# Score matmuls in the two row halves of the array, and the split of the maxima moved to GpSimd

**Trace summary.** The page is one execution under the profiler, slowest core; times in us unless marked ns, Lnnn a source line. Parts: engine busy times, 40 slices in busy tenths (PEclk is TensorE's granted clock), DMA queues, the critical chain, the costliest instruction groups (busy, mean ns, idle before and its releaser), DMA issues. The chain is left out here.

```text
span 5107.3 us, 109896 instructions
## 1 busy us (share of the span) xinstructions
PE 4566.1 (89%) x35272; PEld 2458.4 (48%) x35780; DVE 3444.5 (67%) x6196; ACT 2879.8 (56%) x5320; POOL 194.2 (4%) x446
## 2 busy tenths in 40 slices
PE   3879999999999997999967899999999966996999
PEld 1523333333333335888845233333333324665998
DVE  6567777777777774555564888888888868774322
ACT  3636666666666674333335577777777752442554
POOL 3000000000000000000000000000000000000000
PEclk8979999999999997999978899999999988996999
DMA  5922111211221111000029212122221203111000
GB/s 182 283 70 51 45 44 45 51 45 45 45 50 46 39 35 50 1 0 0 0 63 302 55 42 47 41 49 45 46 47 41 47 28 120 41 40 50 1 0 17
DMA packets 272463, 286.87 MB, mean 56 GB/s; under 512 B 24612, under 2 KB 212728, under 8 KB 271224
## 3 DMA queue, kind: packets, MB, share of 16 engines
q1 hardware_dynamic: 272216, 283.20, 21.5%
HBM read 173.62 MB, written 108.31 MB: 55 GB/s over the span
## 5 line engine op out<-in xcount | busy, mean ns | idle before, releaser
L831 ACT ACTIVATE arenaA<-psum 128x512 f32<-128x512 f32 (+2 forms) x3840 | 2081.3, 581 | 1055.5 <-PE psum L739 846.6
L862 DVE TENSOR_REDUCE mp<-psum 128x1 f32<-128x802 f32 x2048 | 2004.3, 990 | 549.7 <-PE psum L699 532.3
L699 PE MATMUL psum<-kst,arenaA 128*128 128x401 bf16 x4096 | 1069.9, 344 | 76.9 <-DMA kss<-ks_d 24.7
L739 PE MATMUL psum<-arenaA,kst 128*128 128x512 bf16 (+1 forms) x2947 | 1065.0, 388 | 60.9 <-issue 55.3
L757 PE MATMUL psum<-arenaA,arenaB 128*32 128x256 f32 x13312 | 1071.2, 394 | 13.3 <-ACT osb L841 7.6
L739 PEld LDWEIGHTS psum<-arenaA,kst 128*128 128x128 bf16 (+1 forms) x3328 | 292.0, 99 | 776.9 <-ACT arenaA L831 609.3
L699 PEld LDWEIGHTS psum<-kst,arenaA 128*128 128x128 bf16 x4096 | 402.3, 99 | 411.2 <-issue 63.4
L1242 PEld LDWEIGHTS psum<-arenaA,arenaB 128*128 128x128 f32 x4096 | 537.1, 191 | 45.4 <-ACT arenaB L1301 1.6
L1242 PE MATMUL psum<-arenaA,arenaB 128*128 (+1 forms) x4096 | 540.7, 275 | 0.9 <-ACT arenaB L1301 0.8
L757 PEld LDWEIGHTS psum<-arenaA,arenaB 128*32 128x32 f32 x13312 | 262.9, 108 | 572.4 <-issue 426.7
L1367 DVE SCALAR_TENSOR_TENSOR arenaB<-psum,stat,arenaB 128x512 f32<-128x512 f32 x256 | 191.7, 749 | 281.5 <-ACT arenaB L1296 273.3
(11 more groups left out here) (168 smaller groups left out, 4214.0 us busy)
## 6 DMA issues: line engine op xcount, KB each, us to landing
kx_d<-arenaB SPq DMA_DIRECT2D x96, 400.2 KB
kst<-kx_d SPq DMA_DIRECT2D x256, 150.1 KB
kst<-kx_d SPq DMA_DIRECT2D x256, 100.1 KB
vx_d<-arenaB SPq DMA_DIRECT2D x32, 768.0 KB
arenaB<-vx_d SPq DMA_DIRECT2D x32, 768.0 KB
arenaA<-qx_d SPq DMA_DIRECT2D x256, 51.0 KB
arenaA<-qs_d SPq DMA_DIRECT2D x256, 51.0 KB
arenaB<-in_ctxT SPq DMA_DIRECT2D x32, 400.2 KB, 5.3
```

Source lines behind the costliest of these rows:

```text
L699: last = pe.matmul(psum[:, bk + m, 0:SC], qst[:, g, hp, e, qt * P:(qt + 1) * P], kst[:, g, hp, k0:k0 + SC], start=True, stop=True)
L739: last = pe.matmul(ps, kst[:, g, hp, t * P:t * P + m], qst[:, g, hp, :, :], start=True, stop=True)
L831: act.activation(p_ring[0:m, grp % 4, 2 * hp:2 * hp + 2, 0:n], psum[0:m, 4 + idx_c % 2, 0:2 * n].rearrange("p (e q) -> p e q", e=2), ACT.E ...
L862: dve.tensor_reduce(mp[:, g % 2, half, qt, je:je + 1], psum[:, bk:bk + 2, 0:SC], AX.XY, ALU.max)\
```

**Starting point.**

- time, median of 3 runs: 5109.12 us (5107.27 to 5116.19)
- span of the profiled execution: 5107.3 us
- TensorE matmul (PE) busy: 4566.1 us, 89%
- TensorE weight load (PEld) busy: 2458.4 us, 48%
- VectorE (DVE) busy: 3444.5 us, 67%
- ScalarE (ACT) busy: 2879.8 us, 56%
- GpSimd (POOL) busy: 194.2 us, 4%
- T matmuls of the cross scores, 128x512: 388 ns mean
- S matmuls of the cross scores, 128x401: 344 ns mean, x4096
- VectorE maxima over 802 columns: 990 ns mean, x2048

**Computes.**

```python
x = x + L0_xattn(layernorm(x), ctx)        # stage a: causal self-attention + cross-attention
x = x + L0_ffn(layernorm(x))               # stage b: gated mixture of 8 experts, top 2
x = x + L1_xattn(layernorm(x), ctx, ctx)   # stage c: cross-attention alone
x = x + L1_ffn(layernorm(x))               # stages d and e: causal self-attention with RoPE, then experts
...
att = softmax(where(causal, q @ k.T * scale, -inf))     # 256 x 256 per head
attc = softmax(qc @ kc.T * scale)                       # 256 x 1601 per head, ctx is 16 x 1601 x 64
y = att @ v + attc @ vc                                 # stage a: both; stage c: attc alone
```

**Patch.** T and S matmuls take one head's 64 partitions, so one row half of the array. A T unit now holds two head pairs of the same half (two matmuls of 256 columns in place of one of 512), and the S unit behind it is chosen from the other half; their matmuls are issued in alternation. The query tiles have no zeros any more and are half as large. The causal mask is added by two matmuls over 64 rows where one over 128 rows did it. VectorE reduces with a negation and combines the maxima with a minimum; the four operations that split them into three bf16 parts run on GpSimd, which waits between them.

```diff
--- before.py
+++ after.py
...
-        qst, qss = (arenaA[:, lo:lo + 2048].bitcast(BF16).rearrange("p (g j e n) -> p g j e n", g=QUADS, j=2, e=2)
+        qst, qss = (arenaA[:, lo:lo + 1024].bitcast(BF16).rearrange("p (g j n) -> p g j n", g=QUADS, j=2)
                     for lo in (4096, 6144))
...
+        def s_plan(c):
+            order, at = [], {(True, 0): 0, (True, 1): 0, (False, 0): 0, (False, 1): 0}
+            k = 0
+            for i in range(c.NT):
+                while k < (i + 1) * c.NS // c.NT:
+                    e, own = 1 - i % 2, k >= 16 * c.cross
+                    if at[(own, e)] == (2 if own else 8):
+                        e = 1 - e
+                    r = at[(own, e)]
+                    at[(own, e)] += 1
+                    order.append((e, r, None, None) if own else (e, r // 4, r // 2 % 2, r % 2))
+                    k += 1
+            return order
+
+        def s_part(c, k):
+
+            return c.s_order[k]
+
+            def s_half(b, g, k, m):
 
                 idx_c = g * c.NS + k
-                if k == 0:
+                if k == 0 and m == 0:
                     pe.wait_ge(s.kq_loaded[g], lin(b, 16 * c.nkq, 16 * c.nkq))
-                if not (isinstance(b, int) and b == 0 and idx_c < 2):
+                if m == 0 and not (isinstance(b, int) and b == 0 and idx_c < 2):
                     pe.wait_ge(s.s_free, lin(b, QUADS * c.NS, idx_c - 1))
                 bk = 2 * (idx_c % 2)
-                if c.cross and k < 16:
-                    j, qt, half = k // 4, k // 2 % 2, k % 2
-                    e, hp = j % 2, j // 2
-                    for m in range(2):
-                        k0 = SSTART[2 * half + m]
-                        last = pe.matmul(psum[:, bk + m, 0:SC], qst[:, g, hp, e, qt * P:(qt + 1) * P],
-                                         kst[:, g, hp, k0:k0 + SC], start=True, stop=True)
+                e, hp, qt, half = s_part(c, k)
+                rows, half64 = slice(64 * e, 64 * e + ROWS), slice(64 * e, 64 * e + 64)
+                ps = psum[:, bk, :]
+                if half is not None:
+                    k0 = SSTART[2 * half + m]
+                    last = pe.matmul(psum[:, bk + m, 0:SC], qst[rows, g, hp, qt * P:(qt + 1) * P],
+                                     kst[rows, g, hp, k0:k0 + SC], start=True, stop=True)
+                elif m == 0:
+                    pe.matmul(ps[:, 0:P], qss[rows, g, hp, 0:P], kss[rows, g, hp, 0:P], start=True, stop=False,
+                              skip_group_check=True)
+                    for h in range(2):
+                        pe.matmul(ps[:, 0:P], sel64[half64, h, :], mask_qk[half64, h, :], start=False, stop=(h == 1),
+                                  skip_group_check=True)
                 else:
-                    j = k - 16 * c.cross
-                    e, hp = j % 2, j // 2
-                    ps = psum[:, bk, :]
-                    pe.matmul(ps[:, 0:P], qss[:, g, hp, e, 0:P], kss[:, g, hp, 0:P], start=True, stop=False,
+                    pe.matmul(ps[:, P:3 * P], qss[rows, g, hp, P:T], kss[rows, g, hp, :], start=True, stop=False,
                               skip_group_check=True)
-                    pe.matmul(ps[:, 0:P], ident16[:, :], mask_qk[:, :], start=False, stop=True, skip_group_check=True)
-                    pe.matmul(ps[:, P:3 * P], qss[:, g, hp, e, P:T], kss[:, g, hp, :], start=True, stop=False,
-                              skip_group_check=True)
-                    last = pe.matmul(ps[:, 2 * P:3 * P], ident16[:, :], mask_qk[:, :], start=False, stop=True,
-                                     skip_group_check=True)
-                last.then_inc(s.s_filled, 1)
-
-            def t_unit(b, g, u, hp):
-
-
-                idx_c = g * c.NT + 2 * u + hp
-                if u == 0 and hp == 0:
+                    for h in range(2):
+                        last = pe.matmul(ps[:, 2 * P:3 * P], sel64[half64, h, :], mask_qk[half64, h, :], start=False,
+                                         stop=(h == 1), skip_group_check=True)
+                if m:
+                    last.then_inc(s.s_filled, 1)
+
+            def t_half(b, g, u, e, hp):
+
+                idx_c = g * c.NT + 2 * u + e
+                if u == 0 and e == 0 and hp == 0:
...
                 own, t, m, n = seg(c, u)
-                ps = psum[0:m, 4 + idx_c % 2, 0:2 * n].rearrange("p (e q) -> p e q", e=2)
+                half64 = slice(64 * e, 64 * e + 64)
+                ps = psum[0:m, 4 + idx_c % 2, 0:2 * n].rearrange("p (j q) -> p j q", j=2)
                 if own is not None:
-                    pe.matmul(ps, kss[:, g, hp, own * P:(own + 1) * P], qss[:, g, hp, :, own * P:T], start=True, stop=False,
-                              skip_group_check=True)
-                    last = pe.matmul(ps[:, :, 0:P], ident16[:, :], mask_kq[:, :].unsqueeze(1).to_broadcast([P, 2, P]),
-                                     start=False, stop=bool(c.cross), skip_group_check=True)
+                    rows = slice(64 * e, 64 * e + (ROWSM if c.cross else ROWS))
+                    pe.matmul(ps[:, hp, :], kss[rows, g, hp, own * P:(own + 1) * P], qss[rows, g, hp, own * P:T],
+                              start=(hp == 0), stop=False, skip_group_check=True)
+                    for h in range(2):
+                        last = pe.matmul(ps[:, hp, 0:P], sel64[half64, h, :], mask_kq[half64, h, :], start=False,
+                                         stop=bool(c.cross) and hp == 1 and h == 1, skip_group_check=True)
                     if not c.cross:
-                        for e in range(2):
-                            last = pe.matmul(ps[:, e, :], pick[:, hp, e, :], mrow[:, g % 2, own * P:T], start=False,
-                                             stop=(e == 1), skip_group_check=True)
+                        last = pe.matmul(ps[:, hp, :], pick[half64, hp, e, :], mrow[half64, g % 2, own * P:T],
+                                         start=False, stop=(hp == 1), skip_group_check=True)
                 else:
-                    last = pe.matmul(ps, kst[:, g, hp, t * P:t * P + m], qst[:, g, hp, :, :], start=True, stop=True)
-                last.then_inc(s.t_filled, 1)
+                    rows = slice(64 * e, 64 * e + ROWSM)
+                    last = pe.matmul(ps[:, hp, :], kst[rows, g, hp, t * P:t * P + m], qst[rows, g, hp, :],
+                                     start=True, stop=True)
+                if hp:
+                    last.then_inc(s.t_filled, 1)
 
...
-                for ev in events or timeline(c, b, g):
+                evs = events or timeline(c, b, g)
+                for n, ev in enumerate(evs):
                     kind = ev[0]
                     if kind == "T":
-                        t_unit(b, g, ev[1], ev[2])
+                        beside = n + 1 < len(evs) and evs[n + 1][0] == "S"
+                        for half in range(2):
+                            t_half(b, g, ev[1], ev[2], half)
+                            if beside:
+                                s_half(*ahead(b, g, 2), evs[n + 1][1], half)
                     elif kind == "S":
-                        b2, g2 = ahead(b, g, 2)
-                        s_unit(b2, g2, ev[1])
+                        if not (n and evs[n - 1][0] == "T"):
+                            for half in range(2):
+                                s_half(*ahead(b, g, 2), ev[1], half)
...
-                n = 12 * c.ns
+                n = 12 * c.ns if c.cross else P
                 for qt in range(2):
-                    last = pe.transpose(mb[0:n, qt * P:(qt + 1) * P], mpt[:, qt * n:(qt + 1) * n], ident16[:, :])
+                    src = mpt[:, qt * n:(qt + 1) * n] if c.cross else mpt_own[:, qt, :]
+                    last = pe.transpose(mb[0:n, qt * P:(qt + 1) * P], src, ident16[:, :])
...
-                if c.cross and k < 16:
-                    j, qt, half = k // 4, k // 2 % 2, k % 2
-                    je = (j % 2) * 2 + j // 2
-                    dve.tensor_reduce(mp[:, g % 2, half, qt, je:je + 1], psum[:, bk:bk + 2, 0:SC], AX.XY, ALU.max)\
+                e, hp, qt, half = s_part(c, k)
+                je = e * 2 + hp
+                if half is not None:
+                    dve.tensor_reduce(mp[:, g % 2, half, qt, je:je + 1], psum[:, bk:bk + 2, 0:SC], AX.XY, ALU.max,
+                                      negate=True)\
                        .then_inc(s.s_free, 1)
                 else:
-                    j = k - 16 * c.cross
-                    je = (j % 2) * 2 + j // 2
                     dve.tensor_reduce(mps[:, g % 2, :, je], psum[:, bk, 0:3 * P].rearrange("p (a n) -> p a n", a=3),
-                                      AX.X, ALU.max).then_inc(s.s_free, 1)
+                                      AX.X, ALU.max, negate=True).then_inc(s.s_free, 1)
 
             def m_part(b, g, k):
 
                 if k == 0:
                     dve.wait_ge(s.s_free, lin(b, QUADS * c.NS, (g + 1) * c.NS))
-                else:
```

(133 more changed lines are left out.)

13 lines of the change are left out of this document (6 added, 7 removed).

**Predicted.** TensorE sets the pace in both cross stages; with row halves overlapping, VectorE then binds. From 5109 us, less 398 overlap and 8 zeroing, plus 65 GpSimd chain and 80 imperfect overlap: 4850 us, 4700 to 5000 in 8 of 10 cases.

**Outcome.** The kernel now needs 6.9% more time.

The changed kernel took 5469.34 us (median of 4 runs, 5435.99 to 5487.93) against 5110.65 us for the kernel before on the same chip: 1.0693 times as long, 95% interval 1.0658 to 1.0728. It is slower, and lies outside the predicted range of 4700 to 5000 us.

What follows compares the result with a forecast made beforehand.

Steps and rivals of the forecast that it cites:

- The step that failed: Both cross stages: TensorE sets the pace, at a granted clock of 0.97 in the first and 1.00 in the second.
- The sum: Whole kernel: 5109 - 398 + 65 - 8 + 80, about 4850 us; the 8 is zeroing saved at the start.
- The path named for a slower outcome: Row halves do not overlap, pairs gain nothing, extra mask matmuls and GpSimd chain leave about 5200 us; slower 0.11.
- The overlap: Cross stages: each of 16 pairs per quad costs S time alone, 0.34 us, hiding 0.21 of T; 3.4 us per quad.
- the 80 us taken off for imperfect overlap: Pairs of T and S matmuls: imperfect overlap may return another 20% of the gain, 80 us.
- VectorE bind once the pairs overlap: Cross stages: VectorE work of 16.1 and 18.4 us per quad then binds, not packed fully; quads at 17.8 and 22.3.
- The GpSimd chain: Self-only stage: four dependent operations end later than VectorE's, TensorE waits about 1 us for each of 64 quads, 65 us.

**Why the prediction was wrong.**

**The forecast was 4850 us, the kernel took 5469.** The main cause is TensorE's clock in stage c, the second layer's cross-attention, a loop that takes one sequence (four quads of four heads) per turn. In its profile 1262 of that stage's 1702 us run at the lower of the two levels (granted 0.50, 1.2 GHz), where the kernel before has none in 1311 us. It takes two things together, and each was run by itself:

1. *A stop at the turn of the loop.* The changed program is longer ahead of stage c and in its TensorE loop (1747 instructions instead of 1539), and the loop comes to lie across 8 blocks of 16384 bytes instead of 7. The 8 are loaded anew in every turn (63 instruction packets in 800 us, none in the kernel before), and TensorE stands still for up to 3.5 us. With 130 drain instructions put ahead of the stage the loop lies in 7 blocks: no packets, no stops, clock 1.00, and stage c took 1167.8 us instead of 1702.5. The whole kernel took 4977 us, median of six (4918 to 5037), against 5112 of the kernel before, and each of the six was shorter than every run of the kernel before.
2. *Score matmuls on half the rows, with which the clock comes back late.* With 128 rows, the same order of matmuls and the same loop across 8 blocks, the stops are there too (2.3 to 3.2 us), but the clock was back after 3 to 7 us, and the kernel took 5178 us. With 51 and 48 rows the lower level lasted 51 to 123 us in each turn, six times until the next stop, while TensorE was busy 20.00 of 20 us.

Stage c by itself, with the time in it at the lower clock:

| stage c | loop in 7 blocks, held | loop in 8 blocks, loaded in each turn |
|---|---|---|
| 128 rows, order of the change | 1313.3 us, 0 low | 1361.8 us, 27 low |
| half rows (the changed kernel, on the left with its loop moved) | 1167.8 us, 28 low | 1702.5 us, 1262 low |

The Trainium skill, in TensorE: Matmul & The Clock Gate, Part 1, says that the default state is throttled and that sustained activity of TensorE releases it. For full rows the traces agree (back within 3 to 7 us). For half rows in stage c they do not: at 3520 to 3540 us the granted clock is 0.50 with TensorE busy throughout. On the code the Trainium skill, in Runtime: NRT & Kernel Launch, section Instruction fetch mechanics, says that TensorE's instruction store is refilled in blocks of 256 instructions and holds 2048 of them, and that a taken branch to a target outside the current window of two pages has to fetch that page first and stalls. The blocks and the stall agree with the traces; the window of two pages does not, because the branch back over a loop in 7 blocks (1539 or 1747 instructions) fetched nothing. Nor does it show here that the store holds 2048, which is 8 blocks: the loop of 1747 instructions across 8 blocks was loaded again in each turn.

**The step that failed** is that the full clock of the kernel before, 0.97 and 1.00 in the two cross stages, was carried over to the kernel after as given. The sum had a gain of 180 us in stage c and of 218 in stage a; stage c lost 392 us and stage a gained 48. The clock stood in the rows that the sum used, and no term asked what a stop would do to it once the matmuls use half the array; nor was the growth of the program counted. The path named for a slower outcome, that row halves do not run side by side, was wrong as well.

**The overlap was right in kind and sized too high.** At full clock a T and an S matmul (the two kinds of score matmul) of opposite halves start 0.01 us apart, and a pair takes 0.36 us instead of 0.57. I expected the quads to go from 20.6 to 17.8 us in stage c and from 25.7 to 22.3 in stage a, 398 us in all. With the loop moved, stage c lost 142.7 us (1310.5 to 1167.8), 2.2 us per quad; in stage a a turn of four quads, from one fall of the clock to the next, takes 92.2 us in the first six turns after against 103.6 before, 2.9 us per quad. Together that would be about 143 + 16 x 11.4 = 325 us if the clock held, some 73 us less than the 398, close to the 80 us taken off for imperfect overlap. It doesn't hold in stage a, where a stop per turn was there before the change: there the gain that was left is 48 us. The sum also had VectorE bind once the pairs overlap. It does not: in stage c with the loop moved VectorE is busy 916.92 of 1040 us and TensorE 1039.70, so TensorE still sets the pace. One place where the pairs gain nothing shows in that kernel's timeline: a group of 1.24 us takes 1.43 where three T matmuls are through before the first S matmul starts (3519.71 to 3521.14 us). (VectorE's work per quad in stage a, given as 19.2 us, comes out of the rows used as 19.1; nothing hangs on it.)

**The GpSimd chain was right in kind and sized too high.** 65 us were set for the four operations that split the maxima in stage d, which has self-attention alone. The split on GpSimd alone lengthened that stage by 24.6 us, 0.38 us per quad, and the whole kernel by 0.4%. In stage c it cost nothing.

**The rivals.** Splitting and alternating the matmuls on all 128 rows took 5125 us at a mean clock of 0.947, so neither shorter matmuls nor more weight loads do it. Putting T and S in the same row half, so that nothing overlaps, took 5834 us at 0.790, so it isn't the overlap. My own first cause for the stop, the reload of 768 KB of values just before it, fell: without the reload the stop of over 3 us was still there, and the kernel took 5349 us in its single run.

**Left open.** What about half rows holds the clock down is not settled: the low stretches last 7 us or 75 in the same loop of stage a, mostly 20 to 34 us in stage c when the halves do not overlap, and there the whole of stage d stayed low. The runs show that rows matter and not what is counted. In the first six turns of stage a the kernel after has the same half rows and stops of 2.8 to 3.4 us, and the clock is back after 7 us each time, so half rows and a stop together do not always hold it down. The kernel with the moved loop also differs from run to run (clock 0.887 to 0.913), and its profiled run has 646 low microseconds in stage a, where the stops remain. A loop of stage a without the stop was not tried; with 2306 instructions it fills more than 7 blocks wherever it lies, so shifting it would not do. Nor was the split on GpSimd run together with full rows and stops.

**What to carry to other kernels.**

Matmuls in opposite row halves do overlap, but they give up something that the full array had: after a stop of TensorE of some 3 us, the full clock may not come back for tens of microseconds. Before such a change, look for stops of TensorE at the turns of loops, and count how many instruction blocks each loop crosses; the q8 line of the page in a stretch inside the loop says whether it is loaded again. When a busy share stays high and an untouched matmul gets longer, read the granted clock before anything else.

**What the runs showed of the hardware that was not expected.**

- Where a TensorE loop lies in the program is worth 48.5 us over 14 turns with full rows and 535 us with half rows: 1747 instructions across 7 blocks of 256 are held, across 8 they are loaded again in each turn, 63 packets of 16384 bytes in 800 us with half rows and 85 with full rows, 9 in a turn.
- TensorE, busy for 20.00 of 20 us with 51- and 48-row score matmuls and the value (PV) matmuls between them, stayed at a granted clock of 0.50; with 128 rows in the same order it returned to 1.00 within 3 to 7 us of a stop.
- Stops of 2.4 to 3.1 us cost the full clock in every turn of the kernel before's stage a; in stage c with full rows, six of 13 stops of 2.3 to 3.2 us did.
- GpSimd's 128x8 operations take 0.19 to 0.20 us and follow each other at 0.37 us when each waits for the one before; on VectorE such operations took 0.17 us at 0.20 us intervals.
